# Twelve tables looked up, fifteen gathered, and four banks to a tile's products

### Which function is being tuned?

```python
e = stack([tbl_f[ids[:, f]] for f in range(27)], axis=1)   # 512 x 27 x 128
z = einsum('bfd,bgd->bfg', e, e)[:, TRIL_I, TRIL_J]        # 351 pairs below the diagonal
h = concatenate([z, dense_ctx], axis=1)                    # 367 wide
h = maximum(h @ W_top1 + b_top1, 0.0)                      # 512
h = maximum(h @ W_top2 + b_top2, 0.0)                      # 256
y = h @ W_top3                                             # 512 x 1
```

### Which lines change?

Feature 18 is gathered and no longer looked up: twelve look-ups of eight chunks (96 chunks, before 106), and 60 gathers (before 56). At the start, the first half of table 0 is loaded ahead of the ids, and table 1 ahead of its row of ids. A tile's product quarters go to four banks of PSUM: the two that they had, and the two of the look-ups (tile 3 uses the filler's bank too). Gathers 43 to 51 wait for one more product quarter each; gather 52 waits for all quarters of tile 2; the seven after it have a small memset of an unused buffer ahead of each. Turns stand at other places in the order of TensorE and ScalarE: turn 8 is before the products, turns 10 and 11 before the last quarter of tile 1.

```diff
@@ -18,14 +18,14 @@
 D = 128
 
 
-LOOKED = [0, 3, 6, 9, 14, 17, 20, 21, 23, 24, 25, 26, 18]
-GATHERED = [[1, 2, 4, 5], [7, 8, 10, 11], [12, 13, 15, 16], [19, 22]]
+LOOKED = [0, 3, 6, 9, 14, 17, 20, 21, 23, 24, 25, 26]
+GATHERED = [[1, 2, 4, 5], [7, 8, 10, 11], [12, 13, 15, 16], [18, 19, 22]]
 
 FEATURE_AT = [*LOOKED, *(f for group in GATHERED for f in group)]
 
 N_LOOK = len(LOOKED)
 
-CHUNKS = [8] * (N_LOOK - 1) + [10]
+CHUNKS = [8] * N_LOOK
 CHUNK_AT = [0, *accumulate(CHUNKS)]
 CHUNKS_MOST = max(CHUNKS)
 N_GATHER = FEATURES - N_LOOK
@@ -42,7 +42,7 @@
 COMPARED = [n - 1 for n in CHUNKS]
 COMPARED_AT = [0, *accumulate(COMPARED)]
 
-VOCAB_AT = [0] * (N_LOOK - 1) + [8]
+VOCAB_AT = [0] * N_LOOK
 ONEHOTS = 10
 SLOTS = 32
 WEIGHTS = 2 * SLOTS
@@ -60,8 +60,10 @@
 PARTS = [(0, 2), (2, 3), (3, 4)]
 WIDEST = 2 * P
 
-CHUNKS_BEFORE = {n: min(CHUNK_AT[N_LOOK], 5 * n // 2 - 20) for n in range(9, 44)}
-QUARTERS_BEFORE = {n: min(8, n - 43) for n in range(44, TILES * N_GATHER)}
+
+CHUNKS_BEFORE = {n: min(CHUNK_AT[N_LOOK], 5 * n // 2 - 20) for n in range(9, 43)}
+LAYERS_FROM = 52
+QUARTERS_BEFORE = {n: n - 42 if n < LAYERS_FROM else 3 * QUARTERS for n in range(43, LAYERS_FROM + 1)}
 
 
 def pairs_in_order():
@@ -108,8 +110,8 @@
             return ctx.enter_context(nc.semaphore(name))
 
         ident = sb("ident", [P, P])
-        vocab_col = sb("vocab_col", [P, 18], I32)
-        vocab = sb("vocab", [P, 18])
+        vocab_col = sb("vocab_col", [P, 8], I32)
+        vocab = sb("vocab", [P, 8])
         ids_all = sb("ids_all", [P, TILES, FEATURES], I32)
 
         early = sb("early", [P, TABLES * CHUNKS_MOST * D])
@@ -132,12 +134,15 @@
         b1 = sb("b1", [P, m1])
         b2 = sb("b2", [P, m2])
         y_sb = sb("y_sb", [1, batch])
+        space = sb("space", [P, TILES * N_GATHER - LAYERS_FROM - 1, P])
 
         ps_l = [ps(f"ps_l{i}", [P, 512]) for i in range(2)]
         ps_z = ps("ps_z", [P, 512])
-        ps_fill = ps("ps_fill", [P, P])
+        ps_fill = ps("ps_fill", [P, 512])
         ps_x = [ps(f"ps_x{i}", [P, 4, P]) for i in range(2)]
         ps_g = [ps(f"ps_g{i}", [P, 512]) for i in range(2)]
+
+        ps_quarters = [[*ps_g, *ps_l], [*ps_g, *ps_l], [*ps_l, *ps_g], [*ps_g, ps_fill, ps_g[0]]]
 
         ps_parts = [ps_l, ps_l, [bank[:, :, :].rearrange("p a b -> p (a b)") for bank in ps_x]]
 
@@ -209,13 +214,13 @@
                 rows = W_top2.rearrange("(c p) n -> p c n", p=P)
                 sp.dma_start(w2[:, 2 * h:2 * h + 2, :], rows[:, 2 * h:2 * h + 2, :]).then_inc(w2_in, DMA)
 
+            sp.dma_start(half(tbl[:, 0, :], 0), half(looked[0], 0)).then_inc(half_in[0], DMA)
             sp.dma_start(ids_all[:, :, :], ids_rows.rearrange("(t p) f -> p t f", t=TILES)).then_inc(ids_in, DMA)
-            for h in range(2):
-                sp.dma_start(half(tbl[:, 0, :], h), half(looked[0], h)).then_inc(half_in[h], DMA)
-
-            sp.wait_ge(half_in[0], DMA)
+            sp.dma_start(half(tbl[:, 0, :], 1), half(looked[0], 1)).then_inc(half_in[1], DMA)
+
+            sp.wait_ge(ids_in, DMA)
+            load_table(1)
             load_row(1)
-            load_table(1)
             load_row(2)
             load_table(2)
             for f in range(3, N_LOOK):
@@ -238,7 +243,6 @@
         def _(pool):
             pool.memset(ident[:, :], 0.0).then_inc(ident_zero, 1)
             pool.iota(vocab_col[:, 0:8], pattern=[[1, 8]], base=0, channel_multiplier=8).then_inc(numbered, 1)
-            pool.iota(vocab_col[:, 8:18], pattern=[[1, 10]], base=0, channel_multiplier=10).then_inc(numbered, 1)
             pool.wait_ge(ident_zero, 1)
             pool.affine_select(out=ident[:, :], in_=ident[:, :], compare_op=ALU.not_equal, fill=1.0,
                                base=0, pattern=[[-1, P]], channel_multiplier=1).then_inc(ident_ready, 1)
@@ -254,6 +258,9 @@
                             pool.wait_ge(chunk_done, CHUNKS_BEFORE[n])
                         if n in QUARTERS_BEFORE:
                             pool.wait_ge(dots, QUARTERS_BEFORE[n])
+                        if n > LAYERS_FROM:
+
+                            pool.memset(space[:, n - LAYERS_FROM - 1, :], 0.0)
                         pool.indirect_dma_start(
                             out=X[:, t % 2, at, :], out_offset=None, in_=tables[f][:, :],
                             in_offset=bass.IndirectOffsetOnAxis(ap=ids_all[:, t, f:f + 1].bitcast(U32), axis=0),
@@ -300,7 +307,6 @@
 
             def products(t, r):
 
-                e = t * QUARTERS + r
                 if r == 0:
                     if t == 0:
                         pe.wait_ge(et_l, N_LOOK)
@@ -308,15 +314,22 @@
                     if turned_before((t + 1) * GROUPS, True):
                         pe.wait_ge(et_x_dve, turned_before((t + 1) * GROUPS, True))
                     pe.wait_ge(et_x_act, turned_before((t + 1) * GROUPS, False))
-                if e >= 2 and e % 2 == 0:
-                    pe.wait_ge(g_dve, e)
-                if e >= 2 and e % 2 == 1:
-                    pe.wait_ge(g_act, e - 1)
+
+                if t == 1 and r % 2 == 0:
+                    pe.wait_ge(g_dve, r + 2)
+                if t == 1 and r % 2 == 1:
+                    pe.wait_ge(g_act, r + 1)
+                if t >= 2 and r == 0:
+                    pe.wait_ge(g_dve, QUARTERS * t)
+                if t >= 2 and r == 1:
+                    pe.wait_ge(g_act, QUARTERS * t)
+                if t == 3 and r == 3:
+                    pe.wait_ge(g_dve, QUARTERS * t + 2)
                 for n in range(STEPS):
                     for h in range(2):
                         first = t * P + 64 * h + 2 * (r * STEPS + n)
                         two = ET[:, first:first + 2, :]
-                        last = pe.matmul(ps_g[e % 2][64 * h:64 * h + WEIGHTS, n * 2 * SIDE:(n + 1) * 2 * SIDE],
+                        last = pe.matmul(ps_quarters[t][r][64 * h:64 * h + WEIGHTS, n * 2 * SIDE:(n + 1) * 2 * SIDE],
                                          two.rearrange("d s f -> d (s f)"), two[:, :, 1:SIDE + 1],
                                          start=True, stop=True)
                 last.then_inc(dots, 1)
@@ -324,7 +337,7 @@
             def fill(n):
 
                 for _ in range(n):
-                    pe.matmul(ps_fill[:, :], ident[:, :], ident[:, :], start=True, stop=True)
+                    pe.matmul(ps_fill[:, 0:P], ident[:, :], ident[:, :], start=True, stop=True)
 
             def turn_z(t):
 
@@ -348,6 +361,11 @@
                 if n == 1:
                     pe.wait_ge(h2_act, n)
                 for m in range(m1):
+
+                    if n == 0 and m == 0:
+                        pe.wait_ge(g_dve, 2 * QUARTERS + 2)
+                    if n == 0 and m == half1:
+                        pe.wait_ge(g_act, 2 * QUARTERS + 2)
                     if n == 1 and m == half1:
                         pe.wait_ge(y_kept, n)
                     for c, (k, kn) in enumerate(k1):
@@ -398,34 +416,33 @@
             look_up(5)
             turn(3)
             look_up(6)
+            turn(4)
             look_up(7)
-            turn(4)
             look_up(8)
+            turn(5)
             look_up(9)
-            turn(5)
+            turn(6)
             look_up(10)
+            turn(7)
             look_up(11)
-            turn(6)
-            look_up(12)
-            turn(7)
+            turn(8)
             fill(3)
             products(0, 0)
             products(0, 1)
             products(0, 2)
             products(0, 3)
-            turn(8)
             turn(9)
             products(1, 0)
             products(1, 1)
             products(1, 2)
+            turn(10)
+            turn(11)
             products(1, 3)
             turn_z(0)
-            turn(10)
-            turn(11)
             products(2, 0)
             products(2, 1)
+            products(2, 2)
             turn_z(1)
-            products(2, 2)
             products(2, 3)
             first_layer(0)
             turn(12)
@@ -457,7 +474,7 @@
 
         def g_of(t, r):
 
-            bank = ps_g[r % 2][:, 0:STEPS * 2 * SIDE].rearrange("j (p s i) -> j s i p", s=2, i=SIDE)
+            bank = ps_quarters[t][r][:, 0:STEPS * 2 * SIDE].rearrange("j (p s i) -> j s i p", s=2, i=SIDE)
             return G[:, t, :, r * STEPS:(r + 1) * STEPS], bank
 
         def packed(t, n):
@@ -573,11 +590,10 @@
             dve.memset(Z[:, :, n_in:len(k1) * P], 0.0).then_inc(edge_ready, 1)
             dve.memset(ET[:, :, FEATURES:SLOTS], 0.0).then_inc(edge_ready, 1)
             dve.wait_ge(vocab_ready, 1)
-            make_onehot(0, 0, 2)
+            make_onehot(0, 0, 3)
             subtract_first(0)
-            make_onehot(0, 2, 4)
             subtract_first(1)
-            make_onehot(0, 4, COMPARED[0])
+            make_onehot(0, 3, COMPARED[0])
             for f in range(1, N_LOOK):
 
                 subtract(f)
@@ -700,7 +716,7 @@
```

(19 more changed lines are left out.)

### What does the profiler show before the change?

How to read it: one execution, slowest core, us unless ns; L and a number is a source line. 1 busy time by engine, 2 the same in 40 slices (tenths; PEclk the granted TensorE clock), 3 DMA queues, 4 the chain that set the end, 5 groups by cost and what they waited for, 6 DMA issues and landing times.

```text
span 115.4 us, 2484 instructions
## 1 busy us (share of the span) xinstructions
PE 103.4 (90%) x952; PEld 84.0 (73%) x952; DVE 80.2 (69%) x167; ACT 66.9 (58%) x114; POOL 62.7 (54%) x64
## 2 busy tenths in 40 slices
PE   4894899999999699999899988875999997899993
PEld 4772678888666388677576878774998875899981
DVE  5794999999999999999999334755345513364131
ACT  5344987987807978999957134559344033345210
POOL 3477777777777787887877766747730000000000
PEclk9999689999999999999999999999999999999999
DMA  3799668967698699968111112211120000000000
GB/s 74 224 333 403 234 173 193 300 171 305 199 334 254 156 371 297 327 182 329 47 45 45 44 47 51 54 45 44 51 47 3 0 0 0 6 6 0 0 0 1
DMA packets 8781, 15.57 MB, mean 135 GB/s; under 512 B 3525, under 2 KB 4037, under 8 KB 8770
## 3 DMA queue, kind: packets, MB, share of 16 engines
q1 hardware_dynamic: 6834, 11.49, 29.8%
q0 software_dynamic: 1792, 3.67, 12.3%
q10 hardware_dynamic: 144, 0.26, 0.9%
HBM read 15.42 MB, written 0.00 MB: 134 GB/s over the span
## 4 chain that ended last, share of the span: by engine, by line
PE 68%; DVE 16%; DMA 6%; ACT 5%; issue 2%; SPq 1%; DVEq 0%
PE ps_l L281 18%; PE ps_l L283 16%; PE ps_g L319 11%; PE ps_l L354 7%; DMA early<-in_tbl 6%; DVE onehot L514 6%; DVE low L495 5%; PE ps_l L371 5%; PE ps_x L298 3%; PE ps_x L354 2%; PE ps_x L371 2%; PE ps_l L384 1%; PE ps_z L338 1%; DVE early L531 1%; DVE early L528 1%
## 5 line engine op out<-in xcount | busy, mean ns | idle before, releaser
L257 POOL DMA_INDIRECT X<-in_tbl,ids_all x56 | 61.9, 1105 | 21.5 <-issue 11.0
L281 PE MATMUL ps_l<-onehot,high 128*128 128x512 f32 x106 | 44.0, 416 | 4.6 <-DVE onehot L514 3.4
L514 DVE TENSOR_SCALAR onehot<-ids_row,vocab 128x512 fp32r<-128x512 int32 x93 | 42.2, 503 | 1.4
L283 PE MATMUL ps_l<-onehot,low 128*128 128x512 f32 x106 | 42.6, 402 | 0.0
L281 PEld LDWEIGHTS ps_l<-onehot,high 128*128 128x128 f32 x106 | 20.4, 192 | 15.2 <-issue 4.9
L283 PEld LDWEIGHTS ps_l<-onehot,low 128*128 128x128 f32 x106 | 20.5, 194 | 2.8
L319 PE MATMUL ps_g<-ET 128*64 128x54 f32 x512 | 16.8, 223 | 4.0 <-DVE early L531 1.8
L319 PEld LDWEIGHTS ps_g<-ET 128*64 128x64 f32 x512 | 15.7, 138 | 5.5 <-DVE early L531 2.3
L626 ACT CAST high<-early 128x1024 fp32r<-128x1024 f32 (+1 forms) x12 | 12.9, 1072 | 9.8 <-DMA early<-in_tbl 9.7
L655 ACT COPY ET<-ps_l 128x512 f32<-128x512 f32 x13 | 14.4, 1105 | 3.6 <-PE ps_l L283 3.6
L495 DVE TENSOR_TENSOR low<-early,high 128x1024 fp32r<-128x1024 f32 (+1 forms) x12 | 14.9, 1243 | 1.7 <-ACT high L626 1.7
(11 more groups left out here) (45 smaller groups left out, 64.8 us busy)
## 6 DMA issues: line engine op xcount, KB each, us to landing
early<-in_tbl SPq DMA_DIRECT2D x11, 512.0 KB, 4.9
ids_row<-in_ids_look SPq DMA_DIRECT2D x12, 256.0 KB, 3.3
w<-in_W_top SPq DMA_DIRECT2D x4, 256.0 KB, 5.5
X<-in_tbl,ids_all POOLq DMA_INDIRECT x56, 3.3
early<-in_tbl SPq DMA_DIRECT2D x1, 640.0 KB, 3.9
early<-in_tbl SPq DMA_DIRECT2D x2, 256.0 KB, 3.3
ids_row<-in_ids_look ACTq DMA_DIRECT2D x1, 256.0 KB, 2.8
w<-in_W_top SPq DMA_DIRECT2D x1, 248.0 KB
```

What stands on the lines that cost most here:

```text
L257: pool.indirect_dma_start(out=X[:, t % 2, at, :], out_offset=None, in_=tables[f][:, :], in_offset=bass.IndirectOffsetOnAxis(ap=ids_all[:, ...
L281: pe.matmul(ps_l[f % 2][:, 0:batch], high[:, f % HIGHS, c, :], onehot[:, at % ONEHOTS, :], start=(c == 0), stop=False)
L283: pe.matmul(ps_l[f % 2][:, 0:batch], low[:, f % RING, c, :], onehot[:, at % ONEHOTS, :], start=False, stop=(c == CHUNKS[f] - 1)).then_inc( ...
L514: dve.tensor_scalar(onehot[:, at % ONEHOTS, :], ids_row[:, f % ROWS, :], vocab[:, VOCAB_AT[f] + c:VOCAB_AT[f] + c + 1], None, ALU.is_equal ...
```

### What were the times without the change?

| what | value |
|---|---|
| median of three runs | 117.29 us |
| the profiled execution | 117.22 us, its span 115.4 us |
| TensorE busy | 103.4 us (90%) |
| VectorE, ScalarE, GpSimd busy | 80.2, 66.9, 62.7 us |
| mean granted TensorE clock | 0.985 of full |

### What did the forecast say?

Look-ups bounded by TensorE and VectorE, then GpSimd's serial gathers holding back tile 3's products: 117.3 - 6.2 (earlier products) - 0.3 (tile 3's banks) + 0.3 (possible lower clock) = 111.1 us, range 109.0 to 113.0.

### Did it help?

Faster: a run takes 4.9% less time than it did.

The changed kernel takes 111.52 us (median of 10 runs, 110.98 to 113.26), against 117.24 us for the kernel before (10 runs, 117.09 to 117.38): a ratio of 0.951, 95% interval 0.9478 to 0.9542. The forecast was 111.1 us within 109.0 to 113.0. The profiled execution took 111.85 us, its span 110.0 us. The time scatters more than before; the executions with a mean granted clock of 1.000 took 111.0 to 111.3 us, all others but one 111.8 us or more.

The account below looks back on a forecast made before the run.

Parts of the forecast that it names:

- a gate that was to cost little: At the 53rd gather, forecast for 77.3 us: already past the gate on the twelfth quarter, so the gate costs little.
- the memsets: Ahead of each of the last seven gathers: 0.20 us each, so seven times 1.47 us, the last starting at 87.6.
- 0.3 us won and 0.3 lost: At tile 3's products: its four banks give some 0.3 us; a possible lower clock after TensorE's idle time adds 0.3.
- The look-up less is the gain: In the look-ups: without the thirteenth, the products start near 61.5 us instead of 67.10, 5.6 us earlier.
- The gathers don't keep pace: GpSimd's gathers: the last lands at 90.1 us, so tile 3's products start near 91.2, against 88 if all kept pace.
- the first layer would start near 76: Product stage: 17.8 us before, of which four banks remove some 3 us of waiting, after products starting near 61.5.
- an idle time of 2 to 3 us and perhaps a lower clock: TensorE before tile 3's products: idle for 2 to 3 us, with 0.3 us added for a possible lower clock after it.
- The earlier loads at the start are mostly hidden: At the start: the gain from the earlier loads is then mostly hidden behind the gathers; no size given.
- Four banks give some 0.3 us more: At tile 3's products: its four banks give some 0.3 us beyond the 6.2 us earlier start.

### Why was the prediction right?

The time was right (111.1 forecast, 111.52 measured, 5.7 us less than before), and so was its main reason: one look-up less, minus what GpSimd's chain of gathers takes back. Several steps on the way were wrong, and that the sum came within 0.4 us is in part luck. The last gather was forecast to start at 87.6 us and started at 88.88: the 40th was 1.4 us later than forecast, a gate that was to cost little (the 53rd gather's wait for tile 2's last quarter) cost 0.9 us, and the memsets were 0.9 us cheaper. The first layer came 3.2 us later than forecast, and this moved the end little, because the last gather landed later still: with turns 10 and 11 put back the first layer started 2.5 us earlier, but tile 3's products only 1.0. And behind tile 3's first product 0.6 us was won, where the forecast had 0.3 us won and 0.3 lost.

**The look-up less is the gain.** The forecast had the products start 5.6 us earlier; they start 6.35 us earlier (60.75 instead of 67.10 us). With one look-up less and nothing else changed they start at 61.79 us, 5.3 earlier. The kernel before with only feature 18 moved from the look-ups to the gathers took 111.84 us against 117.08, so this part alone gives 5.2 of the 5.7 us. This is the main cause of the measured outcome.

**The gathers don't keep pace: right.** The forecast said that with nothing held up by gathers the kernel would take about 108 us, and that GpSimd's chain of sixty gathers, one at a time, would take some 3 us of it back. With four of the sixty gathers left out and the other engines' work the same, the kernel took 106.95 us: the gathers hold up 4.6 us of the 111.52 (4.1 by the ratios to the kernel before on each chip). GpSimd's pace was sized well: 1.25 us a gather once VectorE is quiet, 2.5 us to landing. The last one was forecast to start at 87.6 and started at 88.88 us.

**Where they bite: wrong.** The step that failed is "the first layer would start near 76". It took the product stage as free of waits for gathers, and looked for them at the last turn only. The change also puts turns 10 and 11 ahead of tile 1's last quarter, and turn 11 (the third group of tile 2) needs the 45th gather, which landed at 71.13 us. TensorE waited 2.37 us for it, and then had 0.50 of its clock from 72 to 75 us. From the start of turn 10 to the first layer took 11.03 us (68.15 to 79.18); with the start put back, without that wait, the same work took 7.09 us (68.74 to 75.83). So wait and clock together cost 3.9 us, some 1.5 of it behind the wait (from the quarter after turn 11 to the first layer 7.52 us instead of 6.04), and the first layer started at 79.18. The forecast had an idle time of 2 to 3 us and perhaps a lower clock, but before tile 3's products, where the wait for the gather was only 0.56 us.

**"The earlier loads at the start are mostly hidden": wrong, they cost.** They bring VectorE's second table forward by 0.7 us (its subtraction at 9.36 instead of 10.07 us), but the ids come second in the queue and the first gather starts at 5.01 instead of 4.10 us. The delay grew to 2.05 us by the fifth gather, as the second and the fourth now met VectorE's subtractions; from there GpSimd gets three gathers for each table of 4.43 us, so it isn't made up, and at the 36th it was 2.4 us (57.32 against 54.93). I had given the 40th gather at about 61 us, as before; it started at 62.38. With the start put back alone the 45th gather, which turn 11 needs, started at 66.73 instead of 68.62 us, and the kernel took 109.08 us, 2.4 less than the changed one (2.1 by the ratios). The first 40 gathers were mis-sized, by counting only the end of the look-ups and not their start.

**"Four banks give some 0.3 us more": too small.** This counted tile 3 alone, and put at nothing what the banks do ahead of it. With two banks put back the kernel took 113.86 us, 2.3 more. In the profiled execution 0.6 us of it was in tile 3, and the rest came by the last gather, which started at 90.54 instead of 88.88 us. Up to 1.3 us of it began with one gather that landed late, so the banks' own share is between about 1 and 2.3 us. The gate on the 53rd gather ties the last eight to tile 2's quarters, so what delays the quarters delays the gathers: the 53rd started at 81.20 us there, after 2.78 us of idle time. The forecast had said "this gate costs little"; in the changed kernel it cost 0.9 us. Without that gate and without the memsets the kernel took 111.07 us, some 0.5 us less (not sure by the intervals), since turn 15 was reached just as the last gather landed.

**The memsets: too dear.** I counted 1.47 us for a memset and a gather, by adding 0.20 and 0.03 or so to 1.25. They came every 1.33 to 1.34 us, as the gap ahead of a gather shrank from 0.30 to 0.17 us.

**The half clock came back at a later wait.** With turns 10 and 11 put back behind the quarter, the first layer started 2.5 us earlier and the time stayed at 111.5 us: the last turn then waited 2.09 us for the last gather, 0.50 of the clock followed from 92.5 to 95.6 us, and tile 3's first product to its first layer took 1.55 us more. With the start put back the same came behind a wait of 1.16 us, so a long wait wasn't needed for it. The changed kernel's scatter goes with the mean granted clock in part: four executions at 1.000 took 111.0 to 111.3 us, the eight others 110.98 to 113.26. Which executions get the slow stretch was not settled.

**What the parts are worth together.** The steps can be read in one order, by the ratios to the kernel before: with one look-up less alone 0.9556, with all of the change but the new start 0.9333, with all of it 0.951. So the look-up gives 5.2 us, the banks, turns and gates together 2.6 us more, and the new start takes 2.1 us back. How the 2.6 us divide with the old start was not run.

### What carries over to other kernels?

When work moves from a busy engine to one that issues in series, count that engine's items from its very first instruction, and compare each consumer along the order, not only the last, with the landing of the item that it needs. A load put ahead at the start for the bounding engine can cost more than it gives if the serial engine's first input stands behind it. A reordering that only shifts a wait is worth nothing if the wait comes back later, and a gate between two chains that are both close to the critical path makes each pay for the other's delays.

### What did the runs show of the hardware?

A gather (128 rows of 512 B by an indirect DMA) took GpSimd 0.94 us and 0.30 to the next, for tables of 1,250 to 125,000 rows alike, about 1.0 beside VectorE's one-hot comparisons, and 1.53 where it started within VectorE's two-input subtraction of 1.22 us. It landed 2.5 us after its start once the look-ups' loads were over, and later beside them: turn 4 waited for the 19th gather, which started at 32.04 us, until 39.33. In the look-ups the three gathers (1.53, 0.98 and 1.01, and three gaps of 0.30, together 4.42 us) stay in step with VectorE's 4.43 us for a table, and a delay of the first gathers lasts to the end of the look-ups.

A memset of 128x128 (0.22 us) between two gathers put only 0.09 us on their distance (1.34 against 1.25 us).

TensorE's granted clock went to 0.50 for about 3 us behind a wait of 2.37 us (the changed kernel, before turn 11), behind waits of 2.09 and then 0.62 us (with turns 10 and 11 put back, before tile 3's products), and also behind 1.16 and then 0.61 us (with the start put back, same place). It stayed at 1.00 behind 1.05 and then 0.57 us (turns put back, turn 11) and behind 1.89 us (the changed kernel, in the look-ups). At the start of the second look-up it went to 0.50 behind 2.12 us for VectorE in the kernel before, and stayed at 1.00 behind 2.04 us with the start put back. So the length of the wait alone doesn't tell in these rows whether the clock falls. Where it fell in the products or before tile 3's first layer, it cost 1.5 to 1.55 us. In the second look-up it cost nothing to be seen: that execution of the kernel before took 117.22 us, and the median of all is 117.24. The Trainium skill, page "TensorE: Matmul & The Clock Gate", section "HAM oscillation — how this bites in real kernels", says that a wait of TensorE for a DMA can bring it back to the half clock, so that the next work starts cold. These rows agree that the lower clock can follow a wait for a DMA; they don't show which waits bring it.
